# TensorE's loop over expert tiles: sixteen tiles a round, owner values loaded in smaller groups

**Trace summary.** The page is one execution under the profiler, slowest core; times in us unless marked ns, Lnnn a source line. Parts: engine busy times, 40 slices in busy tenths (PEclk is TensorE's granted clock), DMA queues, the critical chain, the costliest instruction groups (busy, mean ns, idle before and its releaser), DMA issues.

```text
span 835.1 us, 22131 instructions
## 1 busy us (share of the span) xinstructions
PE 765.4 (92%) x6030; PEld 637.6 (76%) x6031; DVE 583.5 (70%) x2018; ACT 470.4 (56%) x1410; POOL 490.7 (59%) x700
## 2 busy tenths in 40 slices
PE   4899999999999999745999999999999999999996
PEld 2566666666666666525989998999899989889996
DVE  2578888888888888753656665666566656388787
ACT  2678888888888888723444444444344444233332
POOL 1125666666666666666555555555555555587776
PEclk9999999999999999967999999999999999999998
DMA  7345756555555555658544444344444445598881
GB/s 200 103 127 168 220 178 180 180 178 176 180 178 176 176 176 163 198 196 286 158 131 122 126 132 129 123 127 131 126 125 127 131 121 164 180 334 276 285 273 45
DMA packets 101890, 142.02 MB, mean 170 GB/s; under 512 B 16171, under 2 KB 83043, under 8 KB 101219
## 3 DMA queue, kind: packets, MB, share of 16 engines
q1 hardware_dynamic: 83235, 96.99, 39.2%
q0 software_dynamic: 14592, 40.99, 13.9%
q10 hardware_dynamic: 4032, 3.67, 1.3%
HBM read 86.73 MB, written 58.82 MB: 174 GB/s over the span
## 4 chain that ended last, share of the span: by engine, by line
PE 85%; DMA 4%; issue 3%; DVE 3%; SPq 1%; ACT 1%; POOL 1%; POOLq 0%; DVEq 0%; ACTq 0%
PE bank L1245 9%; PE bank L1253 9%; PE bank L472 6%; PE bank L1267 6%; PE bank L1269 6%; PE bank L1278 4%; PE bank L1260 4%; PE bank L529 4%; PE bank L419 4%; PE bank L436 4%; PE bank L505 4%; PE bank L547 3%; PE bank L458 3%; PE bank L1316 3%; PE bank L1296 2%
## 5 line engine op out<-in xcount | busy, mean ns | idle before, releaser
L1378 POOL DMA_INDIRECT yt_d<-yo,name_i x160 | 157.8, 986 | 29.4 <-issue 19.9
L771 POOL DMA_INDIRECT xs_d<-rgu,sloti x128 | 128.5, 1004 | 39.5 <-issue 32.5
L1422 DVE TENSOR_TENSOR h<-bank,gated 128x176 f32<-128x176 f32 x160 | 54.7, 342 | 86.5 <-ACT gated L1331 86.0
L1245 PE MATMUL bank<-down_w,rdt 128*128 x320 | 97.6, 387 | 18.5 <-issue 17.4
L1253 PEld LDWEIGHTS bank<-ht,rd_w 88*128 88x128 f32 x640 | 96.6, 191 | 8.4 <-issue 0.4
L1327 ACT ACTIVATE rdt<-bank 128x128 f32<-128x128 f32 x160 | 44.4, 278 | 103.2 <-PE bank L1253 103.1
L1331 ACT ACTIVATE gated<-bank 128x176 f32<-128x176 f32 x160 | 50.8, 318 | 86.6 <-PE bank L1269 86.6
L1253 PE MATMUL bank<-ht,rd_w 88*128 88x128 f32 x640 | 97.6, 274 | 0.0
L1376 POOL TENSOR_TENSOR fence<-ones 128x1 f32<-128x1 f32 x160 | 29.6, 185 | 112.0 <-DVE name_i L1412 111.6
L1411 DVE COPY yo<-bank 128x256 f32<-128x256 f32 x160 | 67.3, 421 | 24.8 <-PE bank L1245 24.6
L1417 DVE COPY ht<-bank 88x256 f32<-88x256 f32 x160 | 67.3, 420 | 21.5 <-PE bank L1260 12.3
(11 more groups left out here) (163 smaller groups left out, 1906.8 us busy)
## 6 DMA issues: line engine op xcount, KB each, us to landing
xg<-xs_d SPq DMA_DIRECT2D x160, 128.5 KB, 2.1
got<-yt_d SPq DMA_DIRECT2D x32, 512.0 KB, 5.3
raw<-in_raw SPq DMA_DIRECT2D x32, 496.0 KB
v<-v SPq DMA_DIRECT2D x128, 34.0 KB, 2.0
xs_d<-in_spare SPq DMA_DIRECT2D x4, 1028.0 KB, 6.3
xin<-in_x SPq DMA_DIRECT2D x32, 128.0 KB
ctxt<-in_ctxt SPq DMA_DIRECT2D x32, 128.0 KB
xres<-in_x SPq DMA_DIRECT2D x32, 128.0 KB
```

The lines of the kernel that those rows point to most:

```text
L771: nc.gpsimd.indirect_dma_start(xs_d, bass.IndirectOffsetOnAxis(sloti[:, b, k:k + 1], 0), rgu[:, b, k, :], None)\
L1245: nc.tensor.matmul(y_ps[b], rdt[:, b, :], weight(down_w, DOWN), start=True, stop=True)\
L1378: nc.gpsimd.indirect_dma_start(yt_d, bass.IndirectOffsetOnAxis(name_i[:, b, :], 0), yo[:, b, :], None)\
```

**Timings so far.**

| what | value |
| --- | --- |
| time, median of 3 | 837.47 us (835.49 to 838.66) |
| the profiled execution, time | 836.83 us |
| the profiled execution, span | 835.1 us |
| TensorE matmul busy | 765.4 us, 92% |
| TensorE weight load busy | 637.6 us, 76% |
| VectorE busy | 583.5 us, 70% |
| ScalarE busy | 470.4 us, 56% |
| GpSimd busy | 490.7 us, 59% |
| granted TensorE clock, mean | 0.979 |
| share of TensorE in the chain that ended last | 85% |
| "issue" in that chain | 3% |

**Reference program.**

```python
def _moe_forward(...):
    ...
    tw, ti = jax.lax.top_k(scores, K)
    tw = tw / (tw.sum(-1, keepdims=True) + 1e-20)
    we = jnp.zeros((T, E), xf.dtype).at[jnp.arange(T)[:, None], ti].add(tw)
    rg = xf @ Rg.T
    ru = xf @ Ru.T
    def expert_fn(Ug_e, Cg_e, Uu_e, Cu_e, Ud_e, Cd_e, w_e, rg, ru):
        g = jax.nn.silu(rg @ Ug_e.T @ Cg_e.T)
        u = ru @ Uu_e.T @ Cu_e.T
        rd = g * u @ Rd.T
        return w_e[:, None] * (rd @ Ud_e.T @ Cd_e.T)
    ...
```

**Change tried.** TensorE's loop now runs rounds of sixteen steps, nine of them; the fourteen-value load is gone. At a round's first step six owner values (BACK) are loaded ahead of the down product. At every fourth step four owner values are loaded between the second turn's transposes and the up product. The down products of the last ten steps of a round take their owner from registers that the up loads of the same round filled. The other engines' loops, all products and all waits on semaphores stay as they are.

```diff
--- before.py
+++ after.py
@@ -1223,26 +1223,31 @@
 
             @block.tensor
             def _(pe):
-                owners = [None]
+                PERIOD, SHORT = 16, 4
+                BACK = DOWN - UP
+                older, owners = [None], [None] * (PERIOD // SHORT)
+
+                def owner_of(s, first, count):
+                    return entries(mybir.EngineType.PE, table[:, 0, :], s + first + LOOK, count, EXPERTS - 1,
+                                   "clamped to the last expert when the table was made")
 
                 def expert(s, ph):
+                    step = ph % PERIOD
                     if at_step(s, 0):
                         pe.wait_ge(table_done, 1)
-                    if ph % AHEAD == 0:
-
-                        owners[0] = entries(mybir.EngineType.PE, table[:, 0, :], s - DOWN + LOOK,
-                                            DOWN - UP + AHEAD, EXPERTS - 1,
-                                            "clamped to the last expert when the table was made")
-
-                    def weight(w, lag):
-                        e = owners[0][DOWN - lag + ph % AHEAD]
+                    if step == 0:
+                        older[0] = owner_of(s, -DOWN, BACK)
+
+                    def weight(w, e):
                         return w[:, bass.ds(e, 1), :].rearrange("p e n -> p (e n)")
+                    down_of = older[0][step] if step < BACK else \
+                        owners[(step - BACK) // SHORT][(step - BACK) % SHORT]
                     i, b = s - DOWN, (ph - DOWN) % 2
                     if live(i, N):
                         pe.wait_ge(rdt_done, i + 1)
                         if past(i, 2):
                             pe.wait_ge(yo_done, 2 * (i - 1))
-                        nc.tensor.matmul(y_ps[b], rdt[:, b, :], weight(down_w, DOWN), start=True, stop=True)\
+                        nc.tensor.matmul(y_ps[b], rdt[:, b, :], weight(down_w, down_of), start=True, stop=True)\
                             .then_inc(ye_psum, 1)
                     i, b = s - RDOWN, (ph - RDOWN) % 2
                     if live(i, N):
@@ -1260,9 +1265,11 @@
                             m = nc.tensor.transpose(ht_ps[b][:, c * P:(c + 1) * P],
                                                     h[:, b, c * HALF:(c + 1) * HALF], ident[:, :])
                         m.then_inc(ht_psum, 1)
+                    if step % SHORT == 0:
+                        owners[step // SHORT] = owner_of(s, -UP, SHORT)
                     i, b = s - UP, (ph - UP) % 2
                     if live(i, N):
-                        w = weight(up_w, UP)
+                        w = weight(up_w, owners[step // SHORT][step % SHORT])
                         pe.wait_ge(xgt_done, i + 1)
                         nc.tensor.matmul(gu_ps[b][:, 0:INNER], xgt[:, b, 0, :], w[:, 0:INNER],
                                          start=True, stop=True)
@@ -1278,7 +1285,7 @@
                             m = nc.tensor.transpose(xgt_ps[:, c * P:(c + 1) * P],
                                                     xg[:, b, c * P:(c + 1) * P], ident[:, :])
                         m.then_inc(xgt_psum, 1)
-                run_experts(pe, expert)
+                pipeline(pe, PERIOD, N, N + LAG, PERIOD, expert)
 
                 def combine(s, ph):
                     i, b = s - 4, ph % 2
```

**Estimate beforehand.** TensorE was taken to bound the expert phase, idling only at round heads. Saving 1.3 us in each of nine rounds gives 11 to 12 us, plus perhaps 1 us around the loop: 826 us, range 820 to 834 us.

**After the run.** Run time went down by 0.95%.

The changed kernel takes 829.45 us, the median of 8 runs (828.33 to 833.74), against 837.57 us (8 runs, 835.49 to 842.01) for the kernel before. The ratio is 0.9905, 95% interval 0.9885 to 0.9925: about 8 us, or 1%, faster. The profiled executions took 829.0 and 836.83 us. Of the executions of the kernel before that were taken beside the experiments further down, one took 1001.89 us at a granted clock of 0.746, and the ratios leave it out.

The account below looks back on a forecast made before the run.

Parts of the forecast that it names:

- the load ends the idle time, not the branch or the code behind it: TensorE's round heads, idle 0.98 or 0.92 us: the sequencer's fourteen-value load, 1.52 us, exceeds its lead over the products.
- a head costs 0.7 us instead of 1.2 us: Head of each TensorE round: six values load in about 1.0 us, 0.5 us less than fourteen, leaving 0.7 us.
- the prediction wrote 23: Expert phase before the change: eighteen rounds of eight, with two loads behind them, lose some 23 us.
- the loads of four at steps 4, 8 and 12 are hidden: Before up products in steady flow: 0.9 to 1.1 us load plus 0.3 us issue fits the 1.5 us lead.
- the load at step 0, the second load of a round, costs 0.4 us: Before a round's first up product: the just-starved sequencer is only 0.8 us ahead, so four values cost about 0.4 us.
- a round of sixteen was to lose 1.1 us: TensorE's new round: 0.7 + 0.4 = 1.1 us lost, where two rounds of eight lose 2.4 us.
- 11 to 12 us: Gain over the nine new rounds of TensorE's loop, at 1.3 us saved in each.
- load time grows along a line with the number of values: Register loads: on the line from SyncE's four (0.89 us) to TensorE's fourteen (1.52 us), six take about 1.0 us.
- about 1 us more comes from the straight parts around the loop: Straight parts around TensorE's expert loop: perhaps 1 us saved beyond the loop's 11 to 12 us.

**Why the prediction was right, and where a term of it was off.**

The main cause of the outcome: TensorE bounds the expert phase, and from 402 to 680 us it stops only where its own sequencer loads the experts' numbers into registers and, with this load, takes longer than it is ahead of the products. The change has nine loop heads (a head is the place of a round's first load) instead of eighteen, with a shorter load at each. The 144 tiles of the loop took 289.34 instead of 297.49 us, 8.15 us less, which is the kernel's whole gain. With the longer loop alone, one load of 22 values and no small ones, the kernel took 830.93 us; with the small loads alone, in the old loop of eight tiles, it took 844.92 us, 7 us more than before. So the longer loop is the gain, 6.25 of the 8.15 us in the 144 tiles, and the smaller loads are a loss at eight tiles a round; on top of the longer loop they took another 1.9 us off the 144 tiles (289.34 against 291.24 us, one profiled execution each).

- **That the load ends the idle time, not the branch or the code behind it: right.** Shifting the table by two words, with no other edit to the kernel before, lengthened each load from 1.52 to 3.64 us and the idle time of a head from 0.98 to 3.04 us. The jump back to the loop's start stayed at a median of 0.21 us in both loops, of eight and of sixteen tiles (the two rows under this item; ns min/median/max, first and last start). The Trainium skill says, in "Runtime: NRT & Kernel Launch", section "Instruction fetch mechanics", that a taken branch whose target lies outside the pages at hand stalls for a fetch. By that rule a loop of twice the length could have cost more at each head; the trace shows no such stall, for the load starts within 0.2 us of the jump's end.

```profile
L77 PEldq COMPARE_BRANCH  x16: 207/208/231, 419.2 to 667.3; - x16
...
L77 PEldq COMPARE_BRANCH  x8: 207/208/236, 434.9 to 660.1; - x8
```

- **That a head costs 0.7 us instead of 1.2 us: right.** The down product at the head starts 2.52 us after the one ahead of it in most rounds, where 1.92 us is normal, so 0.6 us are lost there, and 0.1 us more in the slower first products of the tile behind it. (Twenty heads at the 1.2 us of before are 24 us, where the prediction wrote 23; the forecast does not use it.)
- **That the loads of four at steps 4, 8 and 12 are hidden: right.** They take 1.00 us, and every step around them takes 1.92 us. The sequencer was 1.5 us ahead there before.
- **That the load at step 0, the second load of a round, costs 0.4 us: half of the measured cost.** It was sized from SyncE's load of four values, 0.89 us. TensorE's took 1.11 to 1.25 us there. At one head it took 1.24 us with the sequencer 0.9 us ahead, and the engine idled 0.57 us; with the slower products behind the stops the step lost 0.8 to 0.9 us, of which 0.1 us is the head's. With this load folded into the head's, as ten values at once, the kernel took 823.27 us instead of 829.45 us. This is the term that was mis-sized: a round of sixteen was to lose 1.1 us and lost 1.48 us, so nine rounds brought 8.15 us and not 11 to 12 us.
- **That load time grows along a line with the number of values: wrong as a rule, near enough at the head.** By the durations measured, a load that starts at a word number of the table divisible by four (aligned) takes 0.33 us for four words and 0.25 to 0.33 us for each further group of four, and two words left over add some 0.6 us; one that starts two words off takes 0.25 us for each word. Four values took 0.33 us aligned and 1.00 us two words off; six took 0.97 and 1.50 us; fourteen took 1.52 and 3.64 us; eight, aligned, mostly 0.66 us. The line between SyncE's four, which start at an odd word, and TensorE's fourteen, which start aligned, joined points of two kinds. It gave 1.0 us for six, and 0.95 to 1.07 us were measured, by luck. The Trainium skill gives a floor of some 600 ns for such a load in "DMA: Bandwidth & Descriptors", section "Latency and other measured facts"; the trace disagrees, with 0.33 us for an aligned load of four.
- **That about 1 us more comes from the straight parts around the loop: not in the total.** TensorE ended its expert work 9.2 us earlier (709.06 against 718.30 us), 1.1 us more than the loop gave. But the first scaling of gathered rows started 7.8 us earlier (719.6 against 727.4 us), which is what the span gained (827.3 against 835.1 us). In between, the last stores did not keep up: VectorE's next to last copy of a result waited 1.75 us for a store to leave its buffer, where in the kernel before it waited 0.39 us, for TensorE. That this wait is what took the rest was not tested.

```profile
709.64 0.42 DVE L1418 COPY yo<-bank 128x256 f32<-128x256 f32 x1 [1.75 <-DMA yt_d<-yo,name_i]
```

The time forecast was 826 us, the time measured 829.45 us. The difference is the load at step 0, 0.4 us more than forecast in each of nine rounds.

What stays open: why a load of four that starts two words off takes 1.11 to 1.25 us at step 0 and 1.00 us elsewhere. Aligned, it takes 0.33 us in both places.

**What to carry to other kernels.**

A register load costs an engine nothing as long as its sequencer is ahead by more than the load and the issue behind it take. In the changed kernel a load of 1.00 us was hidden with the sequencer 1.35 us ahead, and one of 1.24 us was not with 0.9 us. So read three numbers before moving one: when the load can start, how long it takes, and when the product behind it could run. Two loads close together can cost more than one larger load, since the second finds the lead used up; here that held at 1.1 to 1.25 us for the second load, and not at 0.33 us. And let a load that is not hidden start at a word number divisible by four and take whole groups of four. With the same sixteen tiles a round, one load of eight at the head and aligned loads of four behind it gave 819.98 us, 829.45 - 819.98 = 9.5 us more, which exceeds the whole change. In the 144 tiles it was 9.4 us: 5.1 us came already with one load of ten values in place of the head's two (823.27 us), the other 4.3 us with eight values (0.66 us) in place of ten (1.25 us).

**What the runs showed of the hardware.**

- A load of registers from the table by TensorE's sequencer took 0.33 us for four words when aligned to four and 0.66 us for eight; with two words left over it took 1.00, 1.25, 1.52 and 2.03 us for 6, 10, 14 and 22, so each further group of four added 0.25 to 0.33 us. When it started two words off it took 0.25 us a word (1.00, 1.50, 3.64 us for 4, 6, 14). Only a shift by two words was tried on TensorE, and word numbers are counted from the table's start.
- TensorE's idle time has a second price when it is long enough: stops of 0.4 to 1.5 us left the granted clock in the loop at 1.0, while behind sixteen of eighteen stops of 3.0 to 3.2 us it fell to the lower of its two levels (1.2 of 2.4 GHz, 0.50 from 432.0 to 434.6 us behind the stop that ended at 430.67 us), and products took up to nearly twice as long (1.02 us instead of 0.60 us for a down product). That made 1.7 us beside the 2.1 us of longer idle time.
